# One layer of attention and experts: another order of the running-maximum tiles, and the output scale inside the weights

**Trace summary.** One profiled execution on the slowest core, in us unless ns is written; L12 is line 12 of the kernel. 1 busy time (PEld: TensorE's weight loads), 2 busy tenths in 40 slices (PEclk: granted clock), 3 DMA queues, 4 the chain that ended last, 5 costly groups with the idle time before them and its releaser, 6 DMA issues.

```text
span 725.9 us, 10902 instructions
## 1 busy us (share of the span) xinstructions
PE 655.3 (90%) x3324; PEld 285.4 (39%) x3324; DVE 459.5 (63%) x979; ACT 382.3 (53%) x506; POOL 221.4 (30%) x293
## 2 busy tenths in 40 slices
PE   3998888999999999999998699998599999999990
PEld 2443453333333333333332243233375445555440
DVE  6673896888878788888887378128906124445163
ACT  2751204778888888888887378841441002333220
POOL 2013526104132132323123101106501714444173
PEclk9999896999999999999999689999778999999996
DMA  8775214505233061331319501124130513555282
GB/s 328 300 186 155 59 49 127 222 21 165 82 71 91 17 194 51 80 87 35 88 46 259 151 23 32 32 61 208 59 116 24 207 59 111 147 164 148 75 241 103
DMA packets 42404, 84.76 MB, mean 117 GB/s; under 512 B 16640, under 2 KB 17280, under 8 KB 40704
## 3 DMA queue, kind: packets, MB, share of 16 engines
q1 hardware_dynamic: 21136, 41.53, 17.9%
q0 software_dynamic: 17776, 36.48, 17.8%
q10 hardware_dynamic: 3456, 6.29, 2.4%
HBM read 55.02 MB, written 28.97 MB: 116 GB/s over the span
## 4 chain that ended last, share of the span: by engine, by line
PE 61%; DVE 15%; DMA 10%; issue 6%; POOL 4%; ACT 2%; SPq 1%; POOLq 0%; DVEq 0%; ACTq 0%
PE ps L1256 21%; PE ps L1385 15%; PE ps L1418 14%; DVE mxh L997 8%; PE ps L1404 6%; DMA rt<-o_d 3%; PE ps L1587 3%; DMA sgu_sb<-in_wqkv 2%; POOL wgu_sb L629 2%; DMA q_ring<-q_parts_d 1%; PE ps L1553 1%; DMA o_d<-r 1%; DVE r L993 1%; DVE tmp L1097 1%; PE ps L1577 1%
## 5 line engine op out<-in xcount | busy, mean ns | idle before, releaser
L743 ACT ACTIVATE rx<-ps 128x1024 f32<-128x1024 f32 x256 | 256.3, 1029 | 73.1 <-PE ps L1404 73.0
L997 DVE TENSOR_REDUCE mxh<-ps 128x1 f32<-128x512 f32 x372 | 239.3, 683 | 32.9 <-PE ps L1385 32.6
L1385 PE MATMUL ps<-k_ring,q_ring 48*128 48x512 f32 x512 | 179.7, 489 | 21.2 <-DVE mxh L997 9.1
L1385 PEld LDWEIGHTS ps<-k_ring,q_ring 48*128 48x128 f32 x512 | 76.4, 190 | 173.4 <-DVE mxh L997 129.0
L1418 PE MATMUL ps<-rx,r 128*32 128x512 f32 x1024 | 141.4, 625 | 0.7 <-ACT rx L743 0.6
L1256 PE MATMUL ps<-r 128*64 128x256 f32 (+1 forms) x320 | 103.2, 470 | 2.2 <-DVE r L1088 2.0
L1404 PE MATMUL ps<-q_ring,k_ring 50*128 50x512 f32 x512 | 100.0, 438 | 3.0 <-issue 1.6
L1256 PE MATMUL ps<-r,sgu_sb 128*128 128x512 f32 x208 | 98.2, 632 | 2.0 <-ACT r L776 2.0
L444 POOL DMA_DIRECT2D q_ring<-rt x32 | 18.6, 586 | 195.2 <-DVE rt L1033 195.2
L993 DVE CUSTOM_DVE_ANT_0 r<-ps,r 128x512 f32<-128x512 f32 x70 | 48.4, 692 | 44.8 <-PE ps L1385 44.8
L1404 PEld LDWEIGHTS ps<-q_ring,k_ring 50*128 50x128 f32 x512 | 51.0, 192 | 35.6 <-ACT rx L743 30.1
(11 more groups left out here) (188 smaller groups left out, 595.2 us busy)
## 6 DMA issues: line engine op xcount, KB each, us to landing
rows_d<-c_bc POOLq DMA_DIRECT2D x4, 1536.0 KB, 11.2
r<-rows_d SPq DMA_DIRECT2D x24, 256.0 KB, 3.3
moe_d<-r ACTq DMA_DIRECT2D x24, 256.0 KB, 3.2
wgu_sb<-in_wmod SPq DMA_DIRECT2D x1, 4096.0 KB, 25.7
q_parts_d<-wgu_sb SPq DMA_DIRECT2D x16, 256.0 KB, 3.3
q_ring<-q_parts_d POOLq DMA_DIRECT2D x32, 128.0 KB, 3.6
o_d<-r SPq DMA_DIRECT2D x16, 256.0 KB, 2.3
r<-in_wd SPq DMA_DIRECT2D x1, 4096.0 KB, 12.8
```

Source lines behind the costliest of these rows:

```text
L743: nc.scalar.activation(probs[:, (2 * s + i) % 4, :], ps[:, 2 * i:2 * i + 2, :].rearrange("p b n -> p (b n)"), ACT.Exp, scale=DH ** -0.5).t ...
L997: V.reduce_max(mxh[:, half, slot:slot + 1], bank, AX).then_inc(max_read, 1)
L1385: T.matmul(bank, q_ring[r, par, half, h, t * P:(t + 1) * P], k_ring[r, par, keys:keys + HALF], start=True, stop=True).then_inc(max_slot, 1)
```

**Old kernel.**

| what | value |
|---|---|
| time, median of 3 (lowest, highest) | 728.97 us (725.39, 729.36) |
| the profiled execution: its time, its span | 727.58 us, 725.9 us |
| busy in the span: PE, DVE, ACT, POOL | 655.3, 459.5, 382.3, 221.4 us |
| PE busy from 240 to 290 us, granted clock | 48.81 of 50 us, 1.00 |
| PE busy from 500 to 540 us, granted clock | 28.97 of 40 us, 0.81 |
| mean of a VectorE reduction, of a combined one | 683 ns, 692 ns |
| projection, four tiles on PE (478.45 to 492.45) | 14.00 us |
| VectorE, one tile to the next (500.05 to 504.71) | 4.66 us |

**Reference program.**

```python
x = hidden                                   # 1024 tokens x 512
h = layernorm(x) * (1 + ca) + sa             # sa, ca, ga, sb, cb, gb = silu(c) @ wmod
q, k, v = bitnet(h, Wq), bitnet(h, Wk), bitnet(h, Wv)     # 32 query heads, 8 key heads, width 16
attn = softmax(q @ k.T / 4) @ v              # over 1024 keys, per head
x = x + ga * bitnet(attn, Wo)
h = layernorm(x) * (1 + cb) + sb
x = x + gb * (top2_of_16_experts(h) + shared_expert(h))

def bitnet(x, w):                            # w: out x in
    s = max(mean(abs(w), axis=1), 1e-8)
    y = (x @ sign(w).T) * (s * scale)        # one factor per output column
    return nan_to_num(y, nan=0, posinf=1e6, neginf=-1e6)
```

**Change tried.** Two things are changed. In the maximum period, a unit's place in its group of four gives another side and key half, the difference tile is now the first and the sum tile the last of four, six of eight quads are folded instead of five, LEAD grows by two, the odd fifth slot of two steps comes first, and ScalarE takes the fold behind both exponentials of the step. In the projection, GpSimd multiplies the scale into the sign weights beforehand, ScalarE copies the tile out of PSUM and makes the mask, VectorE clamps straight from PSUM, and the last reciprocal and division come after the first tiles.

```diff
-LEAD = 46
+LEAD = 48
-FOLDED = (0, 1, 3, 5, 6)
+FOLDED = (0, 1, 2, 4, 5, 6)
...
         def max_unit(u):
-            pair, side = divmod(u, 2)
-            return side, pair // TT, (pair // 2) % (TT // 2), pair % 2
+            quad, r = divmod(u, 4)
+            return (0, 1, 1, 0)[r], quad // (TT // 2), quad % (TT // 2), r // 2
         def role(first, kind, u):
...
-            if first or u % 2 or u // 4 not in FOLDED:
+            if first or u // 4 not in FOLDED:
                 return "unit"
-            return "sum" if u // 2 % 2 else "difference"
+            return ("difference", "unit", "unit", "sum")[u % 4]
...
@@ gpsimd, before the groups @@
+            for m in range(KC):
...
+                nc.gpsimd.tensor_tensor(signw_o[:, m, :], signw_o[:, m, :], rows[:, 2, :], ALU.mult)\
+                    .then_inc(wo_scaled, 1)
@@ gpsimd, the projection @@
-            divide(NKV - 1, 1, 1)
             for t in range(TT):
+                if t == 2:
+                    pool.wait_ge(x_added, 2)
+                    divide(NKV - 1, 1, 1)
+                    pool.wait_ge(oT_ready, 2 * NKV)
...
@@ scalar, a key step @@
-                        if i == 0:
-                            for ahead, n in step_slots(s):
-                                if last and ahead or role(first and not ahead, *PERIOD[n]) != "difference":
-                                    continue
-                                fold(g + ahead, n)
                     if s == 0 and not first:
                         read_o(g - 1, 1)
                     if s == 8:
                         read_o(g, 0)
+                    for ahead, n in step_slots(s):
+                        if not (last and ahead) and role(first and not ahead, *PERIOD[n]) == "difference":
+                            fold(g + ahead, n)
@@ scalar, the projection @@
+            def copy_z(t):
+                act.wait_ge(o_mm, t + 1)
+                if t >= 2:
+                    act.wait_ge(z_ready, t - 1)
+                nc.scalar.activation(z_masks[t % 2], ps[:, t % 3, :], ACT.Square, scale=0.0).then_inc(z_mask, 1)
...
+                nc.scalar.activation(h2[:, t, :], ps[:, t % 3, :], ACT.Copy).then_inc(o_mm_read, 1)
+            copy_z(0)
+            copy_z(1)
             for t in range(TT):
+                if t + 2 < TT:
+                    copy_z(t + 2)
                 deviation(t)
                 normalise(t)
@@ vector, the projection @@
-            reciprocals(NKV - 1, 1)
             def norm_and_scale(t, u):
...
-                    V.tensor_tensor(v, ps[:, t % 3, :], rows[:, 2, :], ALU.mult).then_inc(o_mm_read, 1)
...
-                    V.tensor_scalar(zm, v, 0.0, 0.0, ALU.mult, ALU.not_equal)
-                    clamped = later(V.tensor_scalar(za, v, BIG, -BIG, ALU.min, ALU.max))
+                    V.tensor_scalar(za, ps[:, t % 3, :], BIG, -BIG, ALU.min, ALU.max).then_inc(z_clamped, 1)
...
-                    V.copy_predicated(v, zm, za).then_inc(z_ready, 1)
+                    dve.wait_ge(z_mask, t + 1)
+                    V.copy_predicated(v, z_masks[t % 2].bitcast(i32), za).then_inc(z_ready, 1)
...
             for t in range(TT):
                 norm_and_scale(t, t - 2 if t >= 2 else None)
+                if t == 0:
+                    reciprocals(NKV - 1, 1)
@@ tensor, a key step @@
                     score(g, par, s, 1, first)
+                    if s % 8 == 5:
+                        slots(1)
                     slots(2)
...
                     slots(2)
-                    if s % 8 == 5:
-                        slots(1)
@@ tensor, the projection @@
-            pe.wait_ge(sign_ready, 2)
+            pe.wait_ge(wo_scaled, KC)
...
                 if t >= 3:
+                    pe.wait_ge(z_mask, t - 2)
+                    pe.wait_ge(z_clamped, t - 2)
                     pe.wait_ge(o_mm_read, t - 2)
```

More of the change, by code:

```diff
@@ L125, in build @@
         inv = r3[:].rearrange("p (m n) -> p m n", m=KC)
+        z_masks = [tmp[:, 0, :], tmp[:, 2, :]]
         x_res = wgu_flat[:, LATE * KC * 2 * I:].rearrange("p (t n) -> p t n", n=D)
@@ L218, in build @@
         z_scaled, x_added = sem("z_scaled"), sem("x_added")
+        wo_scaled, z_mask, z_clamped = sem("wo_scaled"), sem("z_mask"), sem("z_clamped")
         h2_ready, h2_t, h2T_ready, logits = sem("h2_ready"), sem("h2_t"), sem("h2T_ready"), sem("logits")
@@ L548, in _ @@
             group_v(1, 1, 2, 2)
+            pool.wait_ge(sign_ready, 2)
+            for m in range(KC):
+                pool.wait_ge(vg_ready, 2)
+                if m > 0:
+                    pool.wait_ge(wo_scaled, m)
+                nc.gpsimd.tensor_tensor(signw_o[:, m, :], signw_o[:, m, :], rows[:, 2, :], ALU.mult)\
+                    .then_inc(wo_scaled, 1)
+            pool.wait_ge(wo_scaled, KC)
             zero_rows(per * (KC - 1), TILES - per * (KC - 1))
@@ L559, in _ @@
             group(7, 1, last=True, loads=False)
-            divide(NKV - 1, 1, 1)
             for t in range(TT):
+                if t == 2:
+                    pool.wait_ge(x_added, 2)
+                    divide(NKV - 1, 1, 1)
+                    pool.wait_ge(oT_ready, 2 * NKV)
                 pool.wait_ge(z_ready, t + 1)
                 if t == 0:
-                    pool.wait_ge(oT_ready, 2 * NKV)
+                    pool.wait_ge(oT_ready, 2 * NKV - 1)
                     pool.wait_ge(x2_in, 16)
@@ L783, in shared_silu @@
                 nc.scalar.activation(tmp[:, n % 2, :], ps[:, 6 * (1 - n % 2), :], ACT.Silu).then_inc(s_silu, 1)
+            def copy_z(t):
[4 more added lines that the diff above has]
+                if t == 0:
+                    act.wait_ge(oT_ready, 2 * NKV - 1)
+                if t == TT // 2:
+                    act.wait_ge(oT_ready, 2 * NKV)
+                nc.scalar.activation(h2[:, t, :], ps[:, t % 3, :], ACT.Copy).then_inc(o_mm_read, 1)
+            copy_z(0)
+            copy_z(1)
             for t in range(TT):
+                if t + 2 < TT:
+                    copy_z(t + 2)
                 deviation(t)
@@ L1075, in _ @@
             reciprocals(NKV - 1, 0)
-            reciprocals(NKV - 1, 1)
             def norm_and_scale(t, u):
[L1080 to L1084, removed]
                 if t is not None:
                     v = h2[:, t, :]
-                    dve.wait_ge(o_mm, t + 1)
-                    V.tensor_tensor(v, ps[:, t % 3, :], rows[:, 2, :], ALU.mult).then_inc(o_mm_read, 1)
                 if u is not None:
@@ L1101, in norm_and_scale @@
                 if t is not None:
-                    dve.wait_ge(dve_chain, clamped)
+                    dve.wait_ge(z_clamped, t + 1)
                     replaced = later(V.scalar_tensor_tensor(out=za, in0=v, scalar=0.0, in1=za, op0=ALU.max,
```

**Predicted.** The prediction took TensorE to bound the attention, with a 2.71 us step unchanged. It summed 728.97 - 5.2 (projection) + 0.95 (lead) + 1.35 (late group) - 1.0 (odd slot) = 725.1 us and predicted 725.0 us, range 718 to 731.

**Outcome.** New time over old: 0.989, so faster.

The changed kernel takes 719.51 us (median of 7 runs, 715.92 to 723.19); the kernel before, run beside it, takes 728.97 us (7 runs, 725.39 to 736.93). The ratio is 0.989 with a 95% interval of 0.9858 to 0.9922, that is 8.0 us less (5.7 to 10.4). The profiled execution of the changed kernel took 715.92 us, the lowest of its seven; so the two spans, 714.0 and 725.9 us, lie further apart than the ratio says.

What follows compares the result with a forecast made beforehand.

Steps and rivals of the forecast that it cites:

- faster by over 0.5%: Whole kernel: outcome given chance 0.48, against 0.39 for within 0.5% and 0.13 for slower.
- The largest term: Projection behind the attention: five VectorE passes per tile fall to three, shared matmuls begin earlier, -5.2 us.
- the term for the late group: Attention group waiting for its sums until 412.63: stands half a step further back when they land, +1.35 us.
- Fewer passes: Projection tile loop: three VectorE passes instead of five bring a tile from 4.66 us below TensorE's 3.5 us.
- The clamp: Projection, VectorE: the clamp that took 1.49 us would take the scaling's 0.69 us.
- the copy of tile 6 stands behind the first modulations: Projection, ScalarE: copy behind the first two modulations, so the fourth modulation ends near 515.8.
- 2.71 again: Attention key step: TensorE bound, both array halves full, so the step stays at 2.71 us.
- The microsecond forecast from the step with the transpose: Attention: the odd slot's new place may win some 0.07 us in each of 14 such steps, about 1 us.
- VectorE's load: Attention: two more folds per group take about 1.4 us from VectorE, which is not the bound.
- Two more unfolded reductions before the first score: Entry to the attention: the larger lead puts two unfolded reductions there, 1.37 us.
- The last group: End of the attention: the larger lead takes one pair of matmuls out, 0.43 us less.
- The way to the other side: Attention: later fold and bank reuse make TensorE wait 0.1 us in 112 steps, +11 us, about 736; slower 0.13.

Runs made afterwards that it cites:

- the attention part alone: Kernel before with only the attention half of the diff (lead 48, twelve folds, new orders), old projection: 719.66 us beside 725.33, ratio 0.9893.

**Why the prediction was right about the time and wrong about two of its causes.**

**The main cause of the outcome.** The kernel became 8.0 us faster because the attention got about 5 us shorter and the way from the attention to the gate about 4 us shorter, with some 1.4 us given back before the first score. In the traces with the new attention order (without that of the attention part alone) the stretch from the first score to the last PV took 356.9 to 358.5 us, mean 357.8, and in the two with the old one 362.7 and 363.1: 5.1 us less. From the last PV to the first shared matmul the new projection took 38.6 to 40.3 us, mean 39.4 in four traces, that of the kernel before 43.6: 4.2 us less. The first score came at 116.4 on the mean of five traces against 114.9 of two. 1.4 - 5.1 - 4.2 makes -7.9 us. That this meets the 8.0 us so closely is partly chance, for single stages scatter by more.

The projection's part is shown to come from one order: the last division behind the first two tiles. Of the attention's part about 2.5 us lie in the one group that waits for its sums, 0.8 us in the last group and 1.7 us in the first (45.5 us in four of the traces, 46.3 and 47.6 with the old order). About 1.1 us of the 1.7 are fewer steps at half clock behind the first score, whose number also differs between traces with the same attention; the rest are steps that got 0.1 us shorter. In the five groups between only 0.2 us is left of the 0.02 us per step, because the changed kernel pays for something new there: the fourth step of the third group took 3.17 to 4.32 us instead of 3.02, and in the trace of the changed kernel TensorE waits 1.33 us in it for a load of keys.

**The forecast of 725.0 us** had 4 us of gain; the measured 719.51 lies inside its range of 718 to 731, and "faster by over 0.5%" was the likeliest of its three outcomes. The largest term was the right size for a wrong reason, and the term for the late group had the wrong sign, so the time is better than its working.

**The projection: right size, wrong cause.** The prediction took 5.2 us off here because VectorE had fewer passes per tile and TensorE's 3.5 us would then set the pace. The size was near, 4.2 us. The step that failed is this cause. With the fewer passes kept but the last division put back ahead of the tiles, the stretch took 44.2 us, as before; with the old five passes and only the division (and its reciprocal) moved behind the first tiles it took 39.0 us, as little as with the whole projection part. The granted clock doesn't explain it: 44.2 and 39.0 us both stand at a mean of 0.93, and the new projection took 40.3 us at 0.93 to 0.94 and 38.6 us at 0.97 to 0.98. What held the stage was one dependence: GpSimd had the division ahead of tile 0 in its order, the division waited for the round trip of the last sums through memory, and VectorE had the statistics of tile 0 ahead of its work on tile 2, so it stood there (3.29 us in the kernel before, 5.87 us where the passes were gone and it came there earlier). The Trainium skill says on its page "PSUM — Partial Sum Buffer", section "Engine vs sequencer instructions", that the queues of ScalarE, VectorE and GpSimd are strictly first in, first out; the trace agrees: with the fewer passes and the division first, VectorE took up tile 2 at 493.82, behind that wait, though ScalarE had copied its product at 486.69.

Fewer passes didn't shorten the tile as forecast. The tile loop went from 4.66 to 4.28 us (4.74 us for the tile before): the copy of a tile on ScalarE stands behind the normalisation of an earlier one, which waits for VectorE, so the loop now runs through both engines. The clamp was costed rightly: it took 0.69 us from PSUM with GpSimd at work, while from SBUF in the kernel before it took 0.42 us beside an idle GpSimd (at 489.55) and 1.49 us beside a busy one. The page "SBUF — State Buffer" of the Trainium skill, section "Who interferes with whom", says that VectorE in a mode with two ports contends with GpSimd for a port pair that they share, and that the first to issue holds it for its whole instruction; the three durations agree with that. That the copy of tile 6 stands behind the first modulations was right: VectorE waited 4.78 us for it. A 1.99 us wait of TensorE for the moved division was missed.

**The attention: the bound was misread.** The prediction said that a step is 2.71 us because both halves of TensorE's array are full. They aren't: in the first group of the changed kernel steps of the same matmuls at the same granted clock of 1.00 take 2.60 us, where in that group no step of the kernel before took less than 2.70. In the step of the kernel before whose timeline was read, the last weight load for a score tile started 0.06 us after VectorE's combined reduction (270.50 to 270.56); in one of the changed kernel it starts 0.05 us after ScalarE's fold (266.66 to 266.71). By these releasers the step hangs on the passing of three banks between TensorE and its readers, though PE showed busy 49 of 50 us. What made the steps shorter, the order of the tiles or the place of the fold, was not separated. The number "2.71 again" was nearly right all the same: 2.69 in the loop, 43.7 us per group for 43.95. The microsecond forecast from the step with the transpose didn't come, it stayed at 3.02 us. With ten folds per group instead of twelve, and all else of the change kept, the attention took 356.9 us: VectorE's load was indeed not the bound, as forecast.

**The late group: wrong sign.** The prediction added 1.35 us for the group that waits for its sums. It got shorter: 55.0 to 57.8 us in the traces with the new order, 58.5 and 60.0 with the old one. The prediction held the landing of the sums fixed and forgot that the reciprocal which leads to the next loads hangs on a slot of the period and moves with the lead: the first load of keys is issued 2.54 us ahead of the group's first PV instead of 1.09. With that reciprocal put back by two slots, and the load at 1.33 us, TensorE's wait for the sums ended 26.56 us behind the group's first PV, against 24.30 in the changed kernel and 27.20 before: the earlier reciprocal and the loads behind it account for 2.3 of the 2.9 us. That one group still took 57.2 us, as the granted clock behind the wait stood at 0.53 for 4.4 us only, against 10.9 us in the changed kernel. So the end of the wait is explained, by one run, and the length of the group scatters with the clock behind it.

**The entry and the last group.** Two more unfolded reductions before the first score were forecast at 1.37 us; the means of the traces differ by 1.4 us, but single ones scatter from 113.3 to 117.3, so the term is neither confirmed nor refuted. The last group lost 0.8 us instead of 0.43: one step fewer has slots (its 2.68 us became 1.85).

**The way to the other side**, a fold behind both exponentials that costs 0.1 us per step, didn't come: ScalarE's fold does set the end of the step now, but the step is 0.02 us shorter, not 0.1 us longer.

**What to carry to other kernels.**

Before counting the passes of a stage, look for the first item that every engine's order puts behind a round trip through memory: moving that one division behind two tiles was worth what the moved passes were thought to bring, and the passes alone brought nothing. A busy share near one doesn't show a full engine; compare the same step in another place of the program, and look at what the last weight load before its end waited for. Where loads hang on a slot number, a larger lead moves them too, and with them the end of a later wait.

**What the runs showed of the hardware.**

A step in the unrolled group took 2.60 us where the one in the loop took 2.69 us at the same granted clock of 1.00: ScalarE's fold began 0.54 us after the slots' matmuls had started in the first (130.86 to 131.40) and 0.62 us after in the second (265.44 to 266.06). What makes the fold start later was not tried.

The stretch from the first shared matmul to the rank matmuls has the same work in all traces and took 30.3 us at a mean granted clock of 0.81, 32.4 us at 0.73 and 34.4 us at 0.67 (1.00 is 2.4 GHz; steps at half clock stand at 0.50, 1.2 GHz). The changed projection has it at 30.3 us in two traces and at 34.4 us in two, so of the gain in the profiled pair these 2.0 us can't be put down to the change.
